# Graph attention, 64 graphs on one core: scores ahead of value products, and the fourth graph's output product in two parts around the next group's queries

### What does this kernel compute?

```python
def ref(x, adj, Wq, Wk, Wv, Wo, bv, bo):   # x 64x128x384, adj 64x128x128, 12 heads of 32
    q = (x @ Wq.T).reshape(B, N, 12, 32); k = (x @ Wk.T).reshape(B, N, 12, 32)
    v = (x @ Wv.T + bv).reshape(B, N, 12, 32)
    a = einsum('bnhd,bmhd->bhnm', q, k) * 384 ** -0.5 + adj[:, None]
    a = where(all(a == 0, axis=-1)[..., None], -inf, a)
    a = nan_to_num(softmax(a, axis=-1))
    o = einsum('bhnm,bmhd->bnhd', a, v).reshape(B, N, 384)
    return layernorm(x + o @ Wo.T + bo)
```

### Which lines change?

TensorE: in each step the scores come ahead of the value products, and wait themselves for the copies that free their banks. In the third step the fourth graph's output product leaves `first_half`: its first third comes behind the transposes, the rest behind the next group's first keys and queries. VectorE: the scaling of a step's last row block moves behind the wait for the next step's scores, and the logits follow it directly; in the third step the residuals come behind the logits; the fourth graph's residual and statistics, and the variance, move to the first step of the next group; in the first group the copies of transposed probabilities come earlier. GpSimd: the power for the layer norm moves to the first step, the addition of the output bias to the second. ScalarE: the rounding of the value products moves behind an exponential or the copies, and one copy of queries moves ahead of an exponential.

```diff
@@ -246,7 +247,7 @@
 
             def body(g, prev2, prev, cur, nxt):
                 for s in range(STEPS):
-                    if prev and s == 0:
+                    if prev and s == (1 if cur else 0):
                         for b in range(GB):
                             add_bo(g - 1, b)
                     if nxt and cur and s == 2:
@@ -255,6 +256,9 @@
                             nc.gpsimd.tensor_tensor(xT_lo[:, kc], xT_raw[:, kc], xT_hi[:, kc].bitcast(F32),
                                                     ALU.subtract).then_inc(xT_lo_done, 1)
                     for j in range(GB):
+                        if prev2 and cur and s == 0 and j == 1:
+                            pool.wait_ge(var_eps_done, at(g - 2, 1, 0))
+                            nc.gpsimd.tensor_tensor(inv_std[:], var_eps[:], neg_half[:], ALU.pow).then_inc(inv_std_done, 1)
                         if cur:
                             scale(g, GB * s + j)
                         if nxt and cur and s == 2 and j == 1:
@@ -262,7 +266,7 @@
                             pool.wait_ge(logits_done, at(g, UNITS, UNITS - 1))
                             for b in range(GB):
                                 negate_adj(g + 1, b)
-                        if prev and cur and s == 2 and j == 3:
+                        if prev and cur and not nxt and s == 2 and j == 3:
                             pool.wait_ge(var_eps_done, at(g - 1, 1, 0))
                             nc.gpsimd.tensor_tensor(inv_std[:], var_eps[:], neg_half[:], ALU.pow).then_inc(inv_std_done, 1)
...
@@ -311,7 +315,10 @@
 
             def round_oT(g, c, first):
                 act.wait_ge(values_done, at(g, STEPS, c))
+
                 if c == 0 and not first:
+                    act.wait_ge(out_first_chunk, at(g - 1, 1, 0))
+                if c == 1 and not known(g, 0):
                     act.wait_ge(out_product, at(g - 1, GB, GB - 1))
                 nc.scalar.copy(oT_hi[:, c], ps_oT[:]).then_inc(oT_hi_done, 1)
 
@@ -323,30 +330,33 @@
                     round_weight("o")
                 for s in range(STEPS):
                     w = chunk_of(g, s - 2, prev, cur)
+                    if cur:
+                        exp_unit(g, GB * s, prev)
                     if w and s < 2:
                         round_oT(*w, first=False)
                     if cur:
-                        exp_unit(g, GB * s, prev)
                         if s == 0:
                             copy_qk(g, 2)
                         exp_unit(g, GB * s + 1, prev)
                         if s == 0:
                             copy_qk(g, 3)
-                    if w and s == 2:
-                        round_oT(*w, first=not prev)
                     if (t := chunk_of(g, s - 1, prev, cur)) and (prev or not cur):
                         for j in range(GB):
                             copy_probs_T(t[0], GB * t[1] + j)
+                    if w and s == 2:
+                        round_oT(*w, first=not prev)
                     if cur:
                         exp_unit(g, GB * s + 2, prev)
                         if s == 0:
                             copy_qk(g, 4)
                         if s == 2 and nxt:
                             copy_qk(g + 1, 0)
+                            if prev:
+                                copy_qk(g + 1, 1)
                         exp_unit(g, GB * s + 3, prev)
                         if s == 0:
                             copy_qk(g, 5)
-                        if s == 2 and nxt:
+                        if s == 2 and nxt and not prev:
                             copy_qk(g + 1, 1)
 
@@ -486,58 +496,74 @@
                 for s in range(STEPS):
                     if cur:
                         logits_waits(g, s)
+                        if s:
+                            scale_of_rows(g, GB * s - 1)
+                        elif prev:
+                            scale_of_rows(g - 1, UNITS - 1)
+                        for j in range(GB):
+                            minus_logits(g, GB * s + j)
+                    if cur and not prev and s == 2:
+                        for j in range(GB):
+                            first_probs_T(GB + j)
                     w = chunk_of(g, s - 2, prev, cur)
+                    if prev2 and cur and s == 0:
+
+                        residual(g - 2, 3, ps_proj[OUT_BANK[3]])
+                        statistics(g - 2, 3)
+
+                        dve.wait_ge(stats_done, at(g - 2, GB, GB - 1))
                     if w and s < 2:
                         low_oT(*w)
-                    if prev and cur and s == 2:
-                        residual(g - 1, 0, ps_proj[OUT_BANK[0]])
-                    if cur:
-                        for j in range(GB):
-                            minus_logits(g, GB * s + j)
+                    if prev2 and cur and s == 0:
+                        for b in range(GB):
+                            nc.vector.bn_aggr(mean_var[:, b], stats[:, b]).then_inc(mean_done, 1)
+                        var_plus_eps(g - 2, 0, GB, var_eps_done)
                     if cur and s == 1:
                         v_copy(g, 0, prev)
                         v_copy(g, 1, prev)
                     if prev and cur and s == 2:
+                        residual(g - 1, 0, ps_proj[OUT_BANK[0]])
                         residual(g - 1, 1, ps_proj[OUT_BANK[1]])
-                        residual(g - 1, 2, ps_proj[OUT_BANK[2]])
                     if cur:
                         absolute_max(g, GB * s)
                         scale_of_rows(g, GB * s)
                     if cur and s == 1:
                         v_copy(g, 2, prev)
+                    if cur and not prev and s == 1:
+                        for j in range(GB):
+                            first_probs_T(j)
+                        v_copy(g, 3, prev)
                     if prev and cur and s == 2:
-                        residual(g - 1, 3, ps_proj[OUT_BANK[3]])
+                        residual(g - 1, 2, ps_proj[OUT_BANK[2]])
                     if cur:
                         absolute_max(g, GB * s + 1)
                         scale_of_rows(g, GB * s + 1)
-                    if w and s == 2:
-                        low_oT(*w)
                     if prev and cur and s == 2:
-                        for b in range(GB):
+                        for b in range(3):
                             statistics(g - 1, b)
                     if prev2 and s == 0:
                         dve.wait_ge(inv_std_done, at(g - 2, 1, 0))
                         for b in range(GB):
                             normalise(g - 2, b)
-                    if cur and not prev and s:
-                        for j in range(GB):
-                            first_probs_T(GB * (s - 1) + j)
+                    if w and s == 2:
+                        low_oT(*w)
                     if cur:
                         absolute_max(g, GB * s + 2)
                         absolute_max(g, GB * s + 3)
-                    if prev and cur and s == 2:
-                        for b in range(GB):
-                            mean_and_variance(g - 1, b)
-                        var_plus_eps(g - 1, 0, GB, var_eps_done)
-                    if cur and s == 1:
+                    if prev and cur and s == 1:
                         v_copy(g, 3, prev)
                     if cur:
                         scale_of_rows(g, GB * s + 2)
                     if nxt and cur and s == 1:
                         for kc in range(NC):
                             round_xT(g + 1, kc)
-                    if cur:
-                        scale_of_rows(g, GB * s + 3)
+                    if cur and not nxt and s == 2:
+                        scale_of_rows(g, UNITS - 1)
+                        residual(g - 1, 3, ps_proj[OUT_BANK[3]])
+                        statistics(g - 1, 3)
+                        for b in range(GB):
+                            mean_and_variance(g - 1, b)
+                        var_plus_eps(g - 1, 0, GB, var_eps_done)
                 if not cur and prev:
                     last_layer_norms(g - 1)
@@ -596,9 +622,14 @@
                                          start=(kc == 0 and n == 0), stop=(kc == NC - 1 and n == 2))
                 if NC - 1 in chunks:
                     last.then_inc(out_product, 1)
+                return last
 
             def scores(g, c, prev):
                 pe.wait_ge(qk_copied, at(g, 2 * NC, 2 * c + 1))
+                if c == STEPS - 1:
+                    pe.wait_ge(probs_T_done, at(g, UNITS, GB - 1))
+                elif prev:
+                    pe.wait_ge(probs_T_done, at(g - 1, UNITS, GB * (c + 2) - 1))
                 if c or prev:
                     pe.wait_ge(logits_done, at(g, UNITS, GB * c - 1))
@@ -648,8 +679,8 @@
                         pe.wait_ge(qk_copied, at(g, 2 * NC, 3 + b))
                         project_v(g, b)
                 if s == 2 and prev:
-                    for b in (1, 2, 3):
```

(17 more changed lines are left out.)

### Where does the old version spend its time?

One profiled execution on the slowest core, in us unless ns is written; L12 is line 12 of the kernel. 1 busy time (PEld: TensorE's weight loads), 2 busy tenths in 40 slices (PEclk: granted clock), 3 DMA queues, 4 the chain that ended last, 5 costly groups with the idle time before them and its releaser, 6 DMA issues.

```text
span 634.7 us, 19054 instructions
## 1 busy us (share of the span) xinstructions
PE 610.9 (96%) x5876; PEld 532.9 (84%) x5876; DVE 569.5 (90%) x2562; ACT 469.2 (74%) x1869; POOL 374.5 (59%) x392
## 2 busy tenths in 40 slices
PE   8979999999999999999999999999999999999982
PEld 6757989889798988979889798988979898898971
DVE  5797998999989898998989899899998989899786
ACT  2957688687868877787788768868786887778770
POOL 3566573756747466583747747375674746657342
PEclk9989999999999999999999999999999999999997
DMA  8210031310313122031311303131030312201112
GB/s 286 71 51 19 2 117 52 117 50 3 126 36 116 50 95 70 0 116 50 116 50 41 124 0 116 50 116 50 4 126 35 116 50 88 77 0 52 52 50 100
DMA packets 30663, 44.99 MB, mean 71 GB/s; under 512 B 1200, under 2 KB 28336, under 8 KB 30640
## 3 DMA queue, kind: packets, MB, share of 16 engines
q1 hardware_dynamic: 30640, 44.70, 20.4%
HBM read 32.11 MB, written 12.58 MB: 70 GB/s over the span
## 4 chain that ended last, share of the span: by engine, by line
PE 88%; DVE 6%; DMA 2%; ACT 1%; issue 1%; SPq 1%; POOL 0%; POOLq 0%; DVEq 0%
PE ps_proj L575 30%; PE ps_proj L585 15%; PE ps_proj L595 15%; PE ps_scores L617 13%; PE ps_scores L608 8%; PE ps_oT L629 7%; DVE neg_logits L398 1%; DMA wo_raw<-in_woT 1%; ACT probs L293 1%; DVE abs_max L406 1%; DVE y L467 1%; DVE probs_T L443 1%; DMA out<-y 1%; SPq L173 0%; DVE y L451 0%
## 5 line engine op out<-in xcount | busy, mean ns | idle before, releaser
L293 ACT ACTIVATE probs<-neg_logits,neg_max 128x128 f32<-128x128 f32 x768 | 299.8, 402 | 119.9 <-DVE neg_max L398 119.9
L244 POOL TENSOR_TENSOR probs<-probs,row_scale 128x512 f32<-128x512 f32 x192 | 205.4, 1070 | 236.6 <-DVE row_scale L416 230.9
L398 DVE CUSTOM_DVE_ANT_0 neg_logits<-ps_scores,neg_adj 128x128 f32<-128x128 f32 x768 | 165.5, 286 | 2.4 <-PE ps_scores L608 2.2
L293 ACT ACTIVATION_READ_ACCUMULATOR probs<-neg_logits,neg_max 128x1 f32 x768 | 152.7, 199 | 0.0
L406 DVE TENSOR_REDUCE abs_max<-neg_logits 128x4 f32<-128x512 f32 x192 | 125.9, 676 | 0.0
L309 ACT COPY probs_T<-ps_scores 128x512 f32<-128x512 f32 x184 | 94.4, 599 | 9.2 <-PE ps_scores L617 9.2
L617 PE MATMUL ps_scores<-ident,probs 128*128 128x128 f32 x768 | 92.9, 274 | 2.4 <-POOL probs L244 1.5
L617 PEld LDWEIGHTS ps_scores<-ident,probs 128*128 128x128 f32 x768 | 85.3, 141 | 11.0 <-issue 6.8
L595 PE MATMUL ps_proj<-wo_hi,oT_hi 128*128 128x384 f32 x189 | 65.9, 349 | 2.9 <-DVE oT_lo L421 2.9
L416 DVE SCALAR_TENSOR_TENSOR row_scale<-abs_max,inv_sum 128x4 f32<-128x4 f32 x192 | 62.2, 324 | 6.6
L595 PE MATMUL ps_proj<-wo_hi,oT_lo 128*128 128x384 f32 x189 | 64.0, 338 | 0.0
(11 more groups left out here) (68 smaller groups left out, 1054.1 us busy)
## 6 DMA issues: line engine op xcount, KB each, us to landing
x_rows<-in_x SPq DMA_DIRECT2D x16, 768.0 KB, 4.5
xT_raw<-in_xT SPq DMA_DIRECT2D x15, 768.0 KB, 5.6
out<-y SPq DMA_DIRECT2D x15, 768.0 KB, 3.6
adj_raw<-in_adj SPq DMA_DIRECT2D x16, 256.0 KB, 3.6
xT_raw<-in_xT SPq DMA_DIRECT2D x3, 256.0 KB, 4.9
out<-y SPq DMA_DIRECT2D x2, 384.0 KB, 2.5
wv_raw<-in_wvT SPq DMA_DIRECT2D x1, 576.0 KB, 7.8
wo_raw<-in_woT SPq DMA_DIRECT2D x1, 576.0 KB, 8.2
```

What stands on the lines that cost most here:

```text
L244: nc.gpsimd.tensor_tensor(e, e, row_scale[:, u % E_RING].unsqueeze(2).to_broadcast([P, HC, N]), ALU.mult).then_inc(probs_scaled, 1)
L293: last = nc.scalar.activation(probs[:, r, h], neg_logits[:, u % A_RING, h], ACT.Exp, scale=-1.0, bias=neg_max[:, r, h:h + 1], accum_out=ex ...
L398: last = nc.vector.tensor_tensor_reduce(out=neg_logits[:, u % A_RING, h], in0=ps_scores[h][:, b * N:(b + 1) * N], in1=neg_adj[:, b], scale ...
```

### How fast was the old version?

| | us |
|---|---|
| median of 3 runs | 637.04 (637.03 to 637.05) |
| the profiled execution, its own time | 636.58 |
| its span in the profile | 634.7 |
| TensorE busy (matmuls) | 610.9 (96%) |
| VectorE busy | 569.5 (90%) |
| ScalarE busy | 469.2 (74%) |
| GpSimd busy | 374.5 (59%) |
| TensorE share of the chain that ended last | 88% |

### What did the forecast say?

The prediction took TensorE to bound the kernel where the change acts, with steady groups unchanged. It took 5 us off in the first group and 0.5 us at the end: 637.0 - 5.5 = 631.5 us, range 627.5 to 636.5.

### Faster or slower?

The kernel now needs 1.1% more time.

The changed kernel takes 645.14 us (median; 640.46 to 646.75) against 637.04 before: ratio 1.011, 95% interval 1.0082 to 1.0138, so 8.1 us slower. Its executions are further apart than those of before, and TensorE's mean granted clock differs with them: 640.5 us at 0.994, 644.4 to 646.8 us at 0.988 to 0.983. The profiled execution took 645.92 us with a span of 644.0 us at 0.984, 9.3 us over the span before.

What follows compares the result with a forecast made beforehand.

Steps and rivals of the forecast that it cites:

- the tightest step: Steady groups: TensorE's values (1.1 us) and two output products (3.3 us) cover VectorE's logits, 4.4 us against 3.4 plus a row scale.
- the moved normalisation: Next group's first step: the normalisation and the fourth graph's residual, moved there, fit by the same reckoning of cover.
- A steady group: Steady groups: TensorE is busy 39.93 of 40 us and keeps every product, so length can only stay or grow; expected to stay.
- 5 us off in the first group: First group: earlier probability copies take 2.5 us and 1.65 us off two TensorE waits; about 0.8 us comes from the clock.
- 0.8 us of these 5: First group: of 1.0 us lost to a granted clock of 0.94, about 0.8 us returns if shorter idle no longer lowers it.
- The end: End of the kernel: the last variance comes earlier against the scaling, which may give 0.5 us.
- The way to the other side: All 48 steps: new succession of differently tiled products costs TensorE 0.15 us each, 7.2 us, time about 638.7; slower overall 0.13.

### Why was the prediction wrong?

The forecast was 631.5 us, faster by 5.5; measured were 645.14 us, slower by 8.1. The main cause is one order on GpSimd: the change moved the power for the layer norm (the variance to the power -1/2) behind the first scaling of the next group, VectorE waited 0.99 us for it in every steady group and was still late two steps on, where TensorE had to wait 0.52 us for the logits. With the power put ahead of that scaling, and nothing else changed, the time fell from 645.14 to 636.36 us and the group (four graphs, one sixteenth of the work) from 38.12 to 37.48 us, against 37.64 before the change. A second part goes with the clock: the two executions whose mean granted clock was 0.994 took 640.5 us, 3.5 us over the kernel before, and the other four, at 0.988 to 0.983, 644.4 to 646.8 us.

- **In the tightest step, it said, TensorE covers the logits, 4.4 us against 3.4 plus a row scale.** Both sizes were right (4.4 and 3.4 us measured). The step that failed is that VectorE starts when the scores end. It started 1.3 us later, busy with older work; without the wait for the power it still started 0.7 us later, which the cover just bears. The prediction passed over the moved normalisation as fitting by the same reckoning, and never followed the three-engine path variance, power, normalisation in the new order, where the power stands behind a scaling of 1.04 us.
- **A steady group, it said, can only keep its length or grow.** Wrong in the other direction too. The kernel before had a wait that busy time hides: TensorE was busy 39.93 of 40 us, but in the first step its transposes came at the pace of the logits. From the start of the last products ahead of them to the start of the next products behind them it was 320.31 - 317.65 = 2.66 us:

```profile
317.65 0.86 PE L575 MATMUL ps_proj<-xT_lo,wq_hi 128*128 128x512 f32 x3
...
320.31 0.94 PE L575 MATMUL ps_proj<-xT_hi,wk_hi 128*128 128x512 f32 x3
```

  With scores ahead of values the values cover the logits too, and the same stretch takes 323.97 - 321.60 = 2.37 us in the changed kernel:

```profile
321.60 0.86 PE L601 MATMUL ps_proj<-xT_lo,wq_hi 128*128 128x512 f32 x3
...
323.97 0.95 PE L601 MATMUL ps_proj<-xT_hi,wk_hi 128*128 128x512 f32 x3
```

  Only 0.08 us of the 0.29 us had been idle time; most of the rest is overlap, since records of products that follow each other at once overlap by 0.16 us. The third step pays instead. There the stretch was 307.56 - 305.72 = 1.84 us before, and is 309.96 - 307.38 = 2.58 us after:

```profile
305.72 0.34 PE L595 MATMUL ps_proj<-wo_lo,oT_hi 128*128 128x384 f32 x1
...
307.56 0.94 PE L575 MATMUL ps_proj<-xT_hi,wk_hi 128*128 128x512 f32 x3
```

  The balance, 0.74 - 0.29 = 0.45 us, is about the 0.48 us by which the group grew. Without the wait for the power most of the gain stays: 37.48 us.
- **It took 5 us off in the first group.** None came; the changed kernel is there 1.4 us later. The two waits for VectorE's copies did go, but at the same places TensorE then waited 2.53 us for the rounding of the next inputs, which VectorE does behind the same work as ever, and 1.99 us for ScalarE's copy of the queries. VectorE was nearly always busy up to the logits there (12.86 of 13 us from 25.5 us on, 10.78 of 11.4 us from 43.6 us on), so a new order of its work moves its end little: the logits at the first place began 1.1 us sooner than before (38.59 against 39.70 us), those at the second 0.5 us later (51.80 against 51.30). Little of the first gain was left at the transposes behind these logits (42.95 against 43.22 us): after its 2.53 us of waiting TensorE had four groups of three products to do ahead of them, and three of these took 1.31 to 1.49 us, where 0.86 is usual. With the copy of the queries put earlier the next scores came 1.1 us sooner and those after them only 0.6 us.
- **0.8 us of these 5 rested on a clock that shorter idle time would not lower.** The idle times weren't shorter. In the stretch that this term was sized on, 20 to 40 us, the granted clock did rise from 0.94 to 0.98, but from 40 to 60 us it fell from 0.98 to 0.84. By these rows it is an estimate of 0.04 x 15.56 = 0.6 us gained and 0.14 x 18.01 = 2.5 us lost, more than the 1.4 us by which the start grew.
- **The end was to give 0.5 us.** In the profiled execution it cost 2.3 us. In the last group the fourth residual stood behind the last row scale; TensorE waited 1.74 us for it, and the value products after it ran at little over half their usual pace (1.94 us instead of 1.08). The store of the next to last group's output then took 5.03 us instead of 3.54. With the residual alone moved ahead the kernel took 640.97 us, and the profiled end was 3.8 us shorter: the layer norm ahead of that store 2.4 us sooner, and the store at 3.55 us again. Part of this is clock.
- **The way to the other side that was named, dearer changes between differently tiled products,** did not happen: where the clock is up, scores take 1.10, values 1.01, the projections behind them 4.39 and 4.88 us, in both kernels. The forecast's danger lay in a wait between engines, not on TensorE.

With three placements mended (the power ahead of the scaling, the last group's residual ahead of its last row scale, the first queries' copy ahead of an exponential) the kernel took 632.8 us, ratio 0.9929 to the kernel before. That is near the forecast by luck, not by its reasons: against the span before, the start is 0.6 us longer, the steady stretch 2.8 us shorter (536.4 for 539.2) and the end 1.5 us shorter (30.9 for 32.4).

### What carries over to other kernels?

Where one engine is full and another nearly so, a cover isn't checked by comparing its length with the work behind it alone: ask when the other engine arrives at that work, and follow each moved result through all engines that it passes, in their new order. A full engine can also hide a wait, because busy time doesn't show lost overlap, so compare the distance between the starts of the same products in different steps before calling a stretch unimprovable. And where a wait is to be removed, look for what ends last right behind it.

### What did the runs show of the hardware?

VectorE and GpSimd slow each other. Four normalisations took 2.37 us beside a scaling on GpSimd and 1.65 us alone; a row scale of usually 0.16 us took 0.92 us when a scaling had begun 0.13 us ahead, and ended with it:

```profile
330.43 2.18 POOL L245 TENSOR_TENSOR probs<-probs,row_scale 128x512 f32<-128x512 f32 x2 [2.93 <-DVE row_scale L426]
```

(two scalings; the first, by its usual 1.04 us, ends near 330.43 + 1.04 = 331.47, the row scale at 330.56 + 0.92 = 331.48). The Trainium skill, page "SBUF — State Buffer", section "Who interferes with whom", says that the two share a pair of ports, and that an operation that needs it stands until the other's instruction is done; the trace agrees with its 0.92 us. That is why a power made 1.1 us later cost a group only 0.4 us: VectorE got 0.72 us back by not meeting a scaling. GpSimd is slowed as well: one scaling took 1.25 us beside VectorE's rounding of the next inputs.

```profile
302.58 1.25 POOL L245 TENSOR_TENSOR probs<-probs,row_scale 128x512 f32<-128x512 f32 x1 [0.91 <-DVE row_scale L426]
```

TensorE's granted clock fell after short idle times that followed one another: 1.31 and 1.74 us at the end of the changed kernel, behind which 32 value products took 1.94 us instead of 1.08 and 16 transposes 3.41 us instead of 1.91; and 2.53 us in the first group, behind which it was 0.63 from 38.5 to 42 us (0.65 there in the kernel before, behind 3.14 us). The idle times alone don't tell it: at its end the kernel before idled 1.11, 1.04, 0.48 and 1.75 us, and no product behind them was slower than usual.

The store of the next to last group's output took 5.03 us in the changed kernel and 3.54 us before. Over all profiled kernels it goes with the place of the last group's fourth residual: 4.14 to 5.03 us in the four that have it late, 3.54 to 3.56 us in the three that have it earlier. Why is open.
